# A two-branch graph layer on one core: order of sum evacuation, divisor join, tail gate projections, and the engine that adds x

### What does this kernel compute?

```python
type_sum = adj @ x                                   # for both gates, as the same adj is given twice
attn_a = sigmoid(concat([type_sum, x], 1) @ Wa.T + ba)
attn_b = sigmoid(concat([type_sum, x], 1) @ Wb.T + bb)
h = x @ W_sa
scores = (h @ a_sa[0, :Hd])[:, None] + (h @ a_sa[0, Hd:])[None, :]
e = where(adj != 0, exp(-leaky_relu(scores, 0.01)), 0)
attn = e / (sum(e, axis=1, keepdims=True) + 1e-5)
x_a = attn @ h
x_b = adj @ (x @ W_gcnb) + b_gcnb
out = layernorm(x + sigmoid(attn_a * x_a + attn_b * x_b))
```

### What does the change do?

At a chunk's end, the A sums are evacuated (`high_sums`, `low_sums`) before the step's adjacency copies and edge weights, and the E sums right after those of the next step, each half as soon as it is summed; `e_hi` and `e_lo` of a step are made within that step rather than in the next. TensorE takes the first half of the E accumulators wholly before the second. `join_den` moves behind the E sums and `low_e`, and TensorE's divisor matmuls behind the first gate projection. In the last chunk two of the four gate projections move behind the last E matmuls. The addition of x moves to VectorE for all blocks but the last four. The load of `a_sa` moves to SyncE's queue, eight transposes are added before `spread_s_left(0)`, and `gate_dots` runs a step earlier. The diff, cut:

```diff
+            sp.dma_start(a_bc[:, :], a_sa[0, :].partition_broadcast(P)).then_inc(a_loaded, 16)
...
+                    if h == 0 and t == T - 1:
+                        mm.then_inc(a0_summed, 1)
...
-                for i in range(2):
-                    t = (2 * k + i) % T
-                    for h in range(KH):
-                        if t == 0 and c:
-                            pe.wait_ge(t_lo_ready, 4 * (c - 1) + 3 + h)
+                for h in range(KH):
+                    if k % CPAIRS == 0 and c:
+                        pe.wait_ge(t_lo_ready, 4 * (c - 1) + 3 + h)
+                    for i in range(2):
+                        t = (2 * k + i) % T
...
-                    if h == 0 and k == PAIRS - 1:
+                    if h == 0 and k % CPAIRS == CPAIRS - 1:
...
+            for _ in range(WARM_UP // 2):
+                nc.tensor.transpose(acc[E1][:, 0:P], ident_f[:, :], ident_f[:, :])
...
+                    project(pc, pb, TO_G)
                     if pb == 0:
                         denominators(pc)
-                    pe.wait_ge(t_lo_ready, 4 * pc + 2)
-                    project(pc, pb, TO_G)
-                    pe.wait_ge(t_lo_ready, 4 * pc + 4)
                     if q:
                         pe.wait_ge(mix_ready, q)
                     project(pc, pb, TO_H)
             pe.wait_ge(aq_ready, UNITS)
             pe.wait_ge(t_lo_ready, 4 * LAST + 2)
-            for b in range(BLOCKS):
+            for b in range(2):
                 project(LAST, b, TO_G)
             sum_e_high(PAIRS - 1)
             pe.wait_ge(gated_ready, LAST * BLOCKS)
             pe.wait_ge(z_ready, LAST * BLOCKS)
             denominators(LAST)
             sum_e_low(PAIRS - 1)
+            for b in range(2, BLOCKS):
+                project(LAST, b, TO_G)
             pe.wait_ge(mix_ready, LAST * BLOCKS)
             pe.wait_ge(den_step, 3 * LAST + 1)
...
             def high_sums(c, first):
-                act.wait_ge(a_used if first == A0 else e_used, (c + 1) * (T if first == A0 else CPAIRS))
                 if c:
                     act.wait_ge(proj_a_in_psum if first == A0 else proj_e_in_psum, c * BLOCKS)
-                for i in (first, first + 1):
-                    nc.scalar.activation(t_hi[:, i, :], acc[i][:, :], ACT.Copy).then_inc(t_hi_ready, 1)
...
                 for h in range(KH):
-                    act.wait_ge((e0_summed, e_used)[h], (1, PAIRS)[h])
-                    nc.scalar.activation(t_hi[:, E0 + h, :], acc[E0 + h][:, :], ACT.Copy).then_inc(t_hi_ready, 1)
+                    if first == A0:
+                        act.wait_ge((a0_summed, a_used)[h], (c + 1, (c + 1) * T)[h])
+                    else:
+                        act.wait_ge((e0_summed, e_used)[h], (c + 1, (c + 1) * CPAIRS)[h])
+                    nc.scalar.activation(t_hi[:, first + h, :], acc[first + h][:, :], ACT.Copy).then_inc(t_hi_ready, 1)
...
             for k in range(PAIRS):
-                at = blocks_at(k - AHEAD - 1)
-                if at is not None:
-                    gates(*at)
-                at = blocks_at(k - AHEAD - 3)
-                if at is not None:
-                    normalise(at[0] * BLOCKS + at[1])
+                c, at = k // CPAIRS, k % CPAIRS
+                mixed = blocks_at(k - AHEAD - 1)
+                if mixed is not None:
+                    gates(*mixed)
+                if c and at == 0:
+                    if c == 1:
+                        act.wait_ge(bias_ready, 1)
+                        for side in range(2):
+                            act.wait_ge(dots_ready[side], T)
+                    high_sums(c - 1, A0)
                 if k == 0:
                     row_of_w(0)
                 copy_adj(k)
                 if k in (0, 2, 4, 6):
                     exps(k // 2)
                 scale_adj(k)
+                if c and at == 1:
+                    high_sums(c - 1, E0)
+                done = blocks_at(k - AHEAD - 3)
+                if done is not None:
+                    normalise(done[0] * BLOCKS + done[1])
+                if mixed is not None:
+                    squash(mixed[0] * BLOCKS + mixed[1])
                 if k in (0, 2, 4):
                     high_x(k // 2 + 1)
                 if k == 3:
                     high_bias()
+                if k in (5, 7):
+                    row_of_w((k - 3) // 2)
+                high_e(k)
                 if k == 5:
                     high_w()
-                if k in (5, 7):
-                    row_of_w((k - 3) // 2)
-                if k == CPAIRS + 1:
+                if k == CPAIRS:
                     row_of_w(3)
                     act.wait_ge(dots_ready[0], T)
                     nc.scalar.activation(u_col[:, :], s_col[:, 0, :], ACT.Exp, scale=-SLOPE).then_inc(u_col_ready, 1)
-                if k >= CPAIRS and k % CPAIRS == 0:
-                    if k == CPAIRS:
-                        act.wait_ge(bias_ready, 1)
-                        for side in range(2):
-                            act.wait_ge(dots_ready[side], T)
-                    high_sums(k // CPAIRS - 1, A0)
-                if k:
-                    high_e(k - 1)
-                if k >= CPAIRS and k % CPAIRS == 1:
-                    high_sums(k // CPAIRS - 1, E0)
-                at = blocks_at(k - AHEAD - 1)
-                if at is not None:
-                    squash(at[0] * BLOCKS + at[1])
-            high_e(PAIRS - 1)
             gates(LAST - 1, BLOCKS - 1)
+            high_sums(LAST, A0)
             squash(LAST * BLOCKS - 1)
-            high_sums(LAST, A0)
             normalise(LAST * BLOCKS - 2)
             normalise(LAST * BLOCKS - 1)
-            for b in range(BLOCKS):
+            for b in range(2):
                 gates(LAST, b)
-            high_last_sums()
+            high_sums(LAST, E0)
+            for b in range(2, BLOCKS):
+                gates(LAST, b)
             for b in range(BLOCKS):
                 squash(LAST * BLOCKS + b)
-                if b >= 2:
-                    normalise(LAST * BLOCKS + b - 2)
-            normalise(T - 2)
-            normalise(T - 1)
+                if b == BLOCKS - 1:
+                    normalise(LAST * BLOCKS)
+            for b in range(1, BLOCKS):
+                normalise(LAST * BLOCKS + b)
...
+                if b == 0 and c < LAST:
+                    dve.wait_ge(u_ready, c + 1)
...
+            def residual(q):
+                dve.wait_ge(sig_ready, q + 1)
+                if q >= 2:
+                    dve.wait_ge(out_ready, q - 1)
+                nc.vector.tensor_tensor(y_buf(q), x_sb[:, q, :], mix_buf(q), ALU.add).then_inc(y_ready, 1)
+
...
-                at = blocks_at(k - AHEAD - 1)
-                if at is not None:
-                    scale_attn(at[0] * BLOCKS + at[1])
-                    mix_block(*at)
+                c, at = k // CPAIRS, k % CPAIRS
+                mixed = blocks_at(k - AHEAD - 1)
+                if mixed is not None:
+                    scale_attn(mixed[0] * BLOCKS + mixed[1])
+                    mix_block(*mixed)
+                if c and at == 0:
+                    low_sums(c - 1, A0)
                 edge_weights(2 * k)
                 edge_weights(2 * k + 1)
+                if c and at == 1:
+                    low_sums(c - 1, E0)
...
+                done = blocks_at(k - AHEAD - 2)
+                if done is not None:
+                    residual(done[0] * BLOCKS + done[1])
+                    statistics(done[0] * BLOCKS + done[1])
+                if CPAIRS - 2 <= k < CPAIRS - 2 + T:
+                    gate_dots(k - CPAIRS + 2)
+                low_e(k)
                 if k == 6:
                     low_w()
-                if k >= CPAIRS and k % CPAIRS == 0:
-                    low_sums(k // CPAIRS - 1, A0)
-                if k:
-                    low_e(k - 1)
-                if k >= CPAIRS and k % CPAIRS == 1:
-                    join_den(k // CPAIRS - 1)
-                    low_sums(k // CPAIRS - 1, E0)
-                at = blocks_at(k - AHEAD - 2)
-                if at is not None:
-                    statistics(at[0] * BLOCKS + at[1])
-                if CPAIRS - 1 <= k < CPAIRS - 1 + T:
-                    gate_dots(k - CPAIRS + 1)
-                if at is not None:
-                    shift_of(at[0] * BLOCKS + at[1])
-                at = blocks_at(k - AHEAD)
-                if at is not None:
-                    if at[1] == 0:
-                        over_den(at[0])
-                    gate_sums(*at)
-            low_e(PAIRS - 1)
+                if c and at == 1:
+                    join_den(c - 1)
+                if done is not None:
+                    shift_of(done[0] * BLOCKS + done[1])
+                summed = blocks_at(k - AHEAD)
+                if summed is not None:
+                    if summed[1] == 0:
+                        over_den(summed[0])
+                    gate_sums(*summed)
             scale_attn(LAST * BLOCKS - 1)
```

(46 more changed lines are left out.)

### What does the profiler show before the change?

How to read it: one execution, slowest core, us unless ns; L and a number is a source line. 1 busy time by engine, 2 the same in 40 slices (tenths; PEclk the granted TensorE clock), 3 DMA queues, 4 the chain that set the end, 5 groups by cost and what they waited for, 6 DMA issues and landing times.

```text
span 242.2 us, 3523 instructions
## 1 busy us (share of the span) xinstructions
PE 209.8 (87%) x1172; PEld 170.8 (71%) x1172; DVE 162.0 (67%) x399; ACT 144.5 (60%) x262; POOL 48.9 (20%) x76
## 2 busy tenths in 40 slices
PE   5287998998959999997949999998959999998770
PEld 5265786876748888885738888885738888887570
DVE  0679979768593677767586686766465565678562
ACT  2189578666771748467706748477706758584524
POOL 3010111120011222220132222220031222222043
PEclk9779999999979999999979999999989999999975
DMA  4999999885535729695523949662024426272002
GB/s 144 384 330 379 379 295 284 249 210 147 173 156 108 217 43 223 148 248 120 195 85 114 266 86 204 164 141 57 22 87 141 89 56 139 56 156 65 22 0 87
DMA packets 19441, 39.15 MB, mean 162 GB/s; under 512 B 2016, under 2 KB 7008, under 8 KB 19424
## 3 DMA queue, kind: packets, MB, share of 16 engines
q0 software_dynamic: 4608, 16.78, 32.7%
q1 hardware_dynamic: 14672, 21.89, 25.7%
q10 hardware_dynamic: 144, 0.26, 0.5%
HBM read 20.06 MB, written 2.10 MB: 91 GB/s over the span
## 4 chain that ended last, share of the span: by engine, by line
issue 34%; PE 19%; DVE 17%; ACT 14%; POOL 10%; DMA 4%; POOLq 0%; DVEq 0%; ACTq 0%
PE acc L319 5%; PE acc L333 4%; ACT a_t L445 4%; ACT aq_t L453 4%; POOL den_parts L809 3%; DVE e_t L605 3%; PE acc L341 3%; DMA w_raw<-in_L_gnn_W_sa_dram 3%; POOL rstd L801 3%; POOL y L797 3%; ACT e_hi L460 2%; DVE early L588 2%; DVE t_lo L630 2%; DVE e_lo L613 2%; DMA den_parts<-e_t 2%
## 5 line engine op out<-in xcount | busy, mean ns | idle before, releaser
L333 PE MATMUL acc<-e_hi,x_parts 128*128 128x512 f32 x256 | 70.3, 419 | 8.8 <-DVE t_lo L630 8.8
L605 DVE SCALAR_TENSOR_TENSOR e_t<-w_row,p_col,aq_t 128x512 f32<-128x512 f32 x64 | 45.3, 748 | 40.9 <-ACT aq_t L453 37.6
L319 PE MATMUL acc<-a_t,x_parts 128*128 128x512 f32 x256 | 65.2, 397 | 4.2 <-DVE t_lo L630 3.4
L333 PEld LDWEIGHTS acc<-e_hi,x_parts 128*128 128x128 f32 x256 | 47.5, 196 | 18.7 <-issue 9.2
L319 PEld LDWEIGHTS acc<-a_t,x_parts 128*128 128x128 f32 x256 | 46.9, 190 | 15.4 <-issue 5.6
L445 ACT ACTIVATE a_t<-tp_bank 128x512 fp32r<-128x512 bf16 x64 | 34.6, 593 | 22.6 <-PE tp_bank L306 22.4
L613 DVE TENSOR_TENSOR e_lo<-e_t,e_hi 128x1024 fp32r<-128x1024 f32 x32 | 39.6, 1237 | 3.5 <-ACT e_hi L460 1.3
L453 ACT ACTIVATE aq_t<-tp_bank,q_col 128x512 f32<-128x512 bf16 x64 | 40.7, 697 | 0.1
L341 PE MATMUL acc<-e_lo,x_parts 128*128 128x512 f32 x128 | 36.2, 406 | 2.5 <-DVE e_lo L613 2.5
L809 POOL DMA_DIRECT2D den_parts<-e_t x24 | 20.9, 870 | 79.8 <-DVE e_t L605 77.4
L460 ACT ACTIVATE e_hi<-e_t 128x1024 fp32r<-128x1024 f32 x32 | 34.6, 1080 | 0.0
(11 more groups left out here) (84 smaller groups left out, 185.4 us busy)
## 6 DMA issues: line engine op xcount, KB each, us to landing
raw<-in_adj_dram SPq DMA_DIRECT2D x16, 1024.0 KB, 8.6
den_parts<-e_t POOLq DMA_DIRECT2D x32, 512.0 KB, 5.0
x_sb<-in_x_dram SPq DMA_DIRECT2D x4, 512.0 KB, 10.1
out_dram<-y_out SPq DMA_DIRECT2D x12, 128.0 KB, 3.6
out_dram<-raw SPq DMA_DIRECT2D x4, 128.0 KB, 1.7
early<-in_L_gnn_a_sa_dram ACTq DMA_DIRECT2D x1, 256.0 KB, 5.8
w_raw<-in_L_gnn_W_sa_dram SPq DMA_DIRECT2D x1, 256.0 KB, 6.4
w_raw<-in_L_gnn_W_gcnb_dram SPq DMA_DIRECT2D x1, 256.0 KB, 12.1
```

The source lines that it names most:

```text
L319: mm = nc.tensor.matmul(acc[A0 + h][:, :], x_parts[:, part, t, h * P:(h + 1) * P], a_t[:, u % A_SLOTS, :], start=(t == 0 and part == HI), ...
L333: nc.tensor.matmul(acc[E0 + h][:, :], x_parts[:, part, t, h * P:(h + 1) * P], e_hi[:, k % E_PAIRS, i, :], start=(t == 0 and part == HI), s ...
L605: nc.vector.scalar_tensor_tensor(out=e_t[:, k % E_PAIRS, i, :], in0=w_row[:, c, :], scalar=p_col[:, u % T:u % T + 1], in1=aq_t[:, u % AQ_S ...
```

### What were the times without the change?

| | |
|---|---|
| median of 3 runs | 243.14 us (242.45 to 243.92) |
| the profiled execution | 243.98 us, its span 242.2 us |
| mean granted TensorE clock | 0.948 |
| PE (TensorE) busy | 209.8 us, 87% |
| PEld (weight load) busy | 170.8 us, 71% |
| DVE (VectorE) busy | 162.0 us, 67% |
| ACT (ScalarE) busy | 144.5 us, 60% |
| POOL (GpSimd) busy | 48.9 us, 20% |

### What happened to the run time?

Run time went down by 8.1%.

The changed kernel takes 223.32 us (median of 4 runs, 223.06 to 223.82) beside 242.79 us before (4 runs). The ratio is 0.9195, 95% interval 0.9156 to 0.9234: 8% or about 19.5 us faster. The profiled execution took 223.26 us, its span is 221.4 us, 20.8 us less than before, with a mean granted clock of 0.99. The profiled execution before was one of the longer ones (243.98 us), so the two profiles differ by 1.3 us more than the medians.

The account below looks back on a forecast made before the run. TensorE sets the pace, and its waits can be won: 10 (waits) - 3 (late join) + 3 (clock) + 1.5 (tail) = 11.5 us off 243.1, so about 231.5 us, range 225 to 238 us.

Parts of the forecast that it names:

- Some 10 of the 12.2 us of waits: At the three inner chunk ends, TensorE's waits before the first E (8.8 us) and A (3.4 us) matmuls: some 10 us go.
- Of the slow clock 3 of the 5 us should come back: In about 12 us around each E wait the clock is about 0.86, costing 5.0 us in all; 3 us return.
- About 1 us of new wait at each chunk end: After the first gate projection TensorE needs the join, which now ends late: about 1 us each, 3 us lost in all.
- Between the chunk ends it runs without a gap: TensorE was taken to have no gaps between chunk ends, so its waits there are what the change can win.
- The start: At the kernel's start, the time may move by some tenths either way; the sum has no term for it.
- The tail: Before the last projections, TensorE's wait of 1.7 us is filled with two gate projections, worth about 1.5 us.
- The rival: e_hi and e_lo in their own step cost TensorE 0.5 us in 32 steps: about 248 us; slower by over 0.5%: 0.06.
- the addition of x on VectorE: Moving the addition of x to VectorE removes a handover and costs VectorE a little; counted as nothing.

### Why the prediction's direction held and its size did not

The prediction said that TensorE sets the pace, that its waits at the chunk ends and the slower clock behind them are what the change can win, and that with the tail the sum is 11.5 us. The kernel got 19.5 us faster (242.79 to 223.32 us), and 223.32 us lies below the range of 225 to 238.

**The main cause is the one it named.** The readout of the finished sums is now done before TensorE needs the accumulators again. TensorE's waits for `t_lo` (the low part of the sums, the last step of the readout) before the first A and E matmuls of a chunk went from 3.4 and 8.8 us to none, and the granted clock around the three chunk ends went from 0.86, 0.85 and 0.86 to 1.00. With the sums read out later again, the join of the divisors ahead of the E sums again, and `e_hi` and `e_lo` (the high and low parts of the edge weights) a step later again, the kernel took 239.07 us: 15.6 of the 19.5 us come from the order of this work on ScalarE and VectorE.

**Which move did it.** The prediction laid stress on the join of the divisors (1.23 + 0.69 us) as well as on the earlier readout. Alone the join's place is worth nothing: put back, the kernel took 222.86 us. The later readout put back alone cost 6.6 us (229.51 us), both together 14.9 us (238.79 us). With `e_hi` and `e_lo` a step later on top of both, the time did not move further beyond the noise (239.07 us), though alone this cost 1.5 us. The parts do not add up. Alone, each delay is partly covered by the A matmuls and transposes that TensorE has between the last E matmul of a chunk and the first of the next, or traded for another wait. Together they make waits of 3.0 to 3.7 us, after which eight E matmuls took 3.1 to 3.4 us at a clock of 0.86 around them; after the waits of up to 1.84 us that the later readout makes alone they took 2.1 us, at a clock of 1.00. So the last delay costs twice: its own length, and the clock. The Trainium skill, "TensorE: Matmul & The Clock Gate", Part 1, says that the default state is throttled and that activity releases it; the trace agrees in that matmuls ran slowly behind these long waits.

**The steps that failed are four terms of the sum.** For the chunk ends it had 10 - 3 + 3 = 10 us; by the traces they gave 12.2 - 2.7 + 5.0 = 14.5 us. With the 2.5 us for `e_lo`, which had no term, and 1.1 and 0.7 us more in the tail and in the start, its 11.5 us become 20.3 of the 20.8 us between the two profiled spans.

- "Some 10 of the 12.2 us of waits": all 12.2 went.
- "Of the slow clock 3 of the 5 us should come back": all 5 did, since no long wait was left.
- "About 1 us of new wait at each chunk end" for the late join of the divisors, 3 us: TensorE waited 0.32, 0.62 and 0 us for the divisor. VectorE finished the divisor at 66.1 us in the first of them, while TensorE ended its gate projection at 65.8. But a wait that the prediction did not have came behind it. GpSimd's next DMA of divisors waits for the join, and in the third and fourth chunk its `rstd` for a block of the chunk before stands behind that DMA. VectorE waits 1.79 us for `rstd`, the first gate comes late, ScalarE stands for it, and its next copy of adjacency reaches TensorE 0.92 us late, twice. With the join put back ahead of the E sums, the wait of VectorE for `rstd` and both waits of 0.92 us are gone. With both counted the price was 2.7 us: that the term of 3 us came out near is luck.
- "Between the chunk ends it runs without a gap", so nothing was put down for `e_lo`. In the first chunk TensorE waited 2.5 us for it, which stood in the profile before, and making `e_hi` and `e_lo` in their own step took that away: the kernel with them a step later waits 1.72 and 0.77 us there again. The prediction had this move only as its risk of 0.5 us per step. Put back alone it cost 1.5 us and not 2.5, as it also has a price: with `e_hi` in its own step ScalarE's second copy of adjacency stands behind it and TensorE waits 2.06 us in the start; with all three order changes put back, at the same clock of 1.00 there, it waits 0.91 us.

Two smaller ones. The start was put at some tenths either way and gave 0.7 us. That is a balance: the queue of one load was worth 1.7 us (224.74 us with it put back, where the first E matmul starts later than in the kernel before, at 20.95 for 20.24 us), and the place of `e_hi` takes part of it back. The tail, put at 1.5 us, gave 2.6 us by the two timelines: the wait of 1.69 us before the last 24 matmuls shrank to 0.33 us, and these matmuls ran in 3.1 us at a clock of 1.00 instead of 4.6 us at 0.66. The prediction's term had only the wait. Before, the last projections began on a wait of 1.69 us and went on slowly:

```profile
230.06 0.47 PE L361 MATMUL post_bank<-w_parts,t_hi 128*128 128x256 f32 x2 [1.69 <-DVE t_lo L630]
...
230.53 0.64 PE L361 MATMUL post_bank<-w_parts,t_hi 128*128 128x256 f32 x2
```

After, two gate projections stand in the gap and the wait is 0.33 us:

```profile
210.32 0.48 PE L365 MATMUL post_bank<-w_parts,t_hi 128*128 128x256 f32 x2 [0.33 <-DVE t_lo L631]
...
210.76 0.40 PE L365 MATMUL post_bank<-w_parts,t_hi 128*128 128x256 f32 x2
```

**The rival fell.** It was that making `e_hi` and `e_lo` in their own step ties ScalarE and VectorE in a serial chain that costs 0.5 us in each of the 32 steps. Inside the chunks TensorE has no wait but those for `a_t`; from 20 to 40 us and from 68 to 100 us it is busy all the time. With the two a step later the kernel was 1.5 us slower, not faster.

**What stays open.** That the addition of x on VectorE is worth nothing, as the prediction had it, was not tried by itself. With the three order changes put back 4.0 us (2.9 to 5.1) are left for all the rest. The two timelines put this into the start and the tail: that kernel is 2.4 us ahead of the kernel before at the first E matmul, 2.6 us at the last A matmuls and 5.0 us at the end of the spans (the profiled execution before being one of the longer ones). In between, where most of the additions of x, the half-by-half release and TensorE's E order have their place, they bring 0.2 us together. But this was measured with the long waits in place; as parts hide each other here, what each is worth in the changed kernel stays open, and so does the split of the gain between the readout of the A and of the E sums. The order of waits in the code does tie the place of the addition of x to the late join: GpSimd's stream waits for the join before the first DMA of `add_to_den` in a chunk, and VectorE's statistics now stand ahead of the join, so an addition of x left behind that DMA on GpSimd would close a circle of waits. This is read from the code, not run.

### What carries over to other kernels?

When a bottleneck engine waits at a buffer's turnover, list everything that its producers do between the last use and the release, and move all that is not the release behind it: taken back alone, one item was worth nothing and another 6.6 us, both together 14.9 us. Taking back one part at a time can undercount such a change, so put back pairs as well. Look in the profile for waits at other places that the same reordering touches, such as the 2.5 us for `e_lo` here, before closing the sum, and count the slower matmuls behind a long wait with the wait. When work is moved behind something else, follow its readers on every engine: the join moved late reached TensorE through GpSimd, VectorE and ScalarE.

### What did the runs show of the hardware?

In the middle of the kernels TensorE's eight 128x512 matmuls at a chunk's start took 2.1 us after waits of 1.15, 1.16 and 1.84 us. After waits of 2.51, 2.59, 3.02 and 3.69 us they took 2.96, 3.27, 3.13 and 3.44 us. The length of the wait alone does not decide: near the start of the kernel with the load on ScalarE's queue, eight took 2.09 us after a wait of 2.42 us, and in the tail of the kernel before, the matmuls behind a wait of 1.69 us ran at a granted clock of 0.66 (230 to 235 us). What else decides is not shown.

```profile
18.58 2.09 PE L320 MATMUL acc<-a_t,x_parts 128*128 128x512 f32 x8 [2.42 <-ACT a_t L450]
```

The start differs from kernel to kernel without a cause that these runs show: from 8 to 20 us the granted clock was 0.72 in the kernel before, in the one with the join first and in the one with `e_hi` and `e_lo` a step later, and 1.00 in the changed kernel and the others looked at, though all but the kernel before have the eight added transposes.

Two loads of 256 KB each, issued at the same moment on two queues, landed after 6.2 and 6.0 us; one behind the other on one queue, after 2.9 and 4.3 us from their issues, though one was issued 0.5 us later. In both cases the loads of x and adj were issued on SyncE's queue behind `W_sa`. The Trainium skill, "DMA: Bandwidth & Descriptors", "Queues, rings and completion order", states that each engine goes round-robin between the queue rows that it has work for; by that rule a load that has its own row shares the engines with all that stands on the other one. The trace agrees in that `a_sa` landed later so, at 6.7 instead of 5.5 us of the span, though it was issued 0.5 us earlier. That `W_sa` lands 3.3 us later is more than the rule explains by itself, and its cause is not shown.

The addition of x to a 128x256 block took GpSimd 1.06 us in the median (0.74 to 1.07) and VectorE 0.42 us.
